# Mask of maxima on VectorE, lists moved, first experts' transfers without index bounds

### What does this kernel compute?

```python
x = x + tanh(g_xattn[0]) * L0_xattn(layernorm(x), ctx, ctx, mask, ...)
x = x + tanh(g_ffn[0]) * L0_ffn(layernorm(x), ...)     # 32 experts, top 8, capacity 256
x = x + tanh(g_xattn[1]) * L1_xattn(layernorm(x), ctx, ctx, mask, ...)
x = x + tanh(g_ffn[1]) * L1_ffn(layernorm(x), ...)     # 8 experts, top 2
...
def L0_xattn(q, k, v, attention_mask, ...):
    scores = einsum('bhqd,bhkd->bhqk', wq, wk) / sqrt(Dh)
    scores = where(causal, scores, mask_value)
    scores = scores + attention_mask[:, None, None, :]
    att = softmax(scores, axis=-1)
    out = einsum('bhqk,bhkd->bhqd', att, wv)
```

### Which lines change?

The 128x128 mask of the maxima becomes one of 128x512, and VectorE adds it while it takes the maximum, one instruction for each head and query tile; it writes the sum back over the scores. The maxima now come with their own sign, so the first split negates them. Batch 0's maxima are spread over all 64 steps of the iteration ahead of it, and its first shift rows are sent by ScalarE's queue, not by SyncE's. The lists of batches 6 and 7 get a bank of the scores; batch 6's one-hot work moves from steps 1 to 26 to steps 30 to 37, batch 7's from the same to steps 1 to 8. In the first experts the gathers and the accumulating stores give no bound for the index, and the first expert's weights are transposed ahead of its rows.

```diff
@@ -107,7 +107,7 @@
     c.hide_st = sb(c, ctx, "hide_st", [P, P], BF16)
-    c.hide_max = sb(c, ctx, "hide_max", [P, P], BF16)
+    c.hide_max = sb(c, ctx, "hide_max", [P, S], BF16)
     c.gates = sb(c, ctx, "gates", [P, 4])
@@ -196,7 +196,7 @@
     pool.affine_select(out=c.hide_max[:, :], in_=c.hide_max[:, :], compare_op=ALU.is_ge, fill=HIDDEN,
-                       base=0, pattern=[[-1, P]], channel_multiplier=1).then_inc(c.tables, 1)
+                       base=S - P, pattern=[[-1, S]], channel_multiplier=1).then_inc(c.tables, 1)
     pool.wait_ge(c.tables, 2)
@@ -209,8 +209,7 @@
     3: ("k", 2, 0, 0, 0), 4: ("k", 2, 0, 1, 0), 17: ("shift", 0, 1, 0, 1),
-    18: ("list", -2, 0, 0, 0), 20: ("list", -2, 0, 1, 0), 25: ("list", -2, 0, 2, 0), 28: ("list", -2, 0, 3, 0),
-    8: ("o", -1, 3, 0, 1), 9: ("k", 2, 1, 0, 0), 11: ("n", -1, 0, 0, 1), 12: ("k", 2, 1, 1, 0), 13: ("n", -1, 1, 0, 1),
+        8: ("o", -1, 3, 0, 1), 9: ("k", 2, 1, 0, 0), 11: ("n", -1, 0, 0, 1), 12: ("k", 2, 1, 1, 0), 13: ("n", -1, 1, 0, 0),
     15: ("p", -1, 0, 0, 0), 16: ("p", -1, 0, 1, 0), 19: ("p", -1, 1, 0, 1), 21: ("p", -1, 1, 1, 1),
@@ -225,7 +224,10 @@
 SCATTER_AT = {6: (0, 4), 23: (4, 8), 30: (8, 20), 43: (20, 32)}
-ONE_HOT_AT = (1, 4, 6, 7, 9, 10, 12, 14, 19, 20, 21, 22, 23, 24, 25, 26)
+ONE_HOT_AT = {6: (30, 30, 31, 31, 32, 32, 33, 33, 34, 34, 35, 35, 36, 36, 37, 37),
+              7: (1, 1, 2, 2, 3, 3, 4, 4, 5, 5, 6, 6, 7, 7, 8, 8)}
+LIST_AT = {6: (32, 34, 36, 38), 7: (2, 4, 6, 8)}
+ENLIST_AT = {6: 38, 7: 9}
 
@@ -443,6 +445,10 @@
             return mxb[i % N_MX], N_MAX * n + i - N_MX + 1
+
+        def filling(u):
+            share = STEPS - BEHIND
+            return range(share * u // STEPS, share * (u + 1) // STEPS)
 
@@ -576,8 +582,6 @@
                     stack(nn, 0)
-                if nxt == 0:
-                    shift(nxt, 0)
                 if prev is not None:
...
@@ -701,11 +705,6 @@
                                                  start=i == NT and ii == 0, stop=ii == i - 1)
-                elif kind == "list":
-                    pe.wait_ge(s["lo_rdy"], 4 * (b - LISTED) + part + 1)
-                    for k in range(8):
-                        done = pe.matmul(out[:, N_HI * part:N_HI * (part + 1)], lo1[part % 2][:, k, :], hv[part % 2][:, k, :],
-                                         start=k == 0, stop=k == 7)
                 else:
@@ -713,6 +712,17 @@
                     done.then_inc(full[kind], 1)
+
+            def list_(b, part):
+                n = b - LISTED
+                if part == 0:
+                    wait(pe, evac["list"], n)
+                    pe.wait_ge(s["st_free"], N_SCORE * B)
+                pe.wait_ge(s["lo_rdy"], 4 * n + part + 1)
+                for k in range(8):
+                    last = pe.matmul(stb[0][:, N_HI * part:N_HI * (part + 1)], lo1[part % 2][:, k, :], hv[part % 2][:, k, :],
+                                     start=k == 0, stop=k == 7)
+                last.then_inc(full["list"], 1)
 
@@ -732,9 +742,7 @@
                     last = pe.matmul(out, qst[par][0:rows_used, h, qt * P:(qt + 1) * P], kst[par][0:rows_used, h, 0:nk],
-                                     start=True, stop=not causal)
-                    if causal:
-                        last = pe.matmul(out[:, nk - P:nk], c.identb[:, :], c.hide_max[:, :], start=False, stop=True)
+                                     start=True, stop=True)
                 last.then_inc(s["max_full"], 1)
@@ -807,19 +815,24 @@
                         maxima(cur, u + STEPS - BEHIND)
-                    if u >= BEHIND and nxt is not None:
+                    if u >= BEHIND and nxt is not None and (nxt or layer):
                         maxima(nxt, u - BEHIND)
+                    if nxt == 0 and not layer:
+                        for first_u in filling(u):
+                            maxima(0, first_u)
                     for call, at in enumerate(sorted(VALUE_CALLS)):
...
                             values(cur, (u - at) // 16, call)
+                    if layer == 0 and LISTED <= it - 2 < B and u in LIST_AT[it - 2]:
+                        list_(it - 2, LIST_AT[it - 2].index(u))
                     if u in TRIPS:
...
                             keep({"n": 10, "p": 10 * (t == 0), "y": 90 * (t == 0), "lg": 10}.get(kind, 0), mxb[0])
-                        if item(it, k) is not None and (kind != "list" or layer == 0 and item(it, k) >= LISTED) and (kind not in FRONT or item(it, k) > 0):
+                        if item(it, k) is not None and (kind not in FRONT or item(it, k) > 0):
                             trip(kind, item(it, k), t, part)
@@ -917,6 +930,11 @@
                 act.activation(m3T[hf][:, :], bank_of("shift", hf)[0:3 * HALF, :], ACT.Copy).then_inc(evac["shift"], 1)
+                if n == 0 and hf == 0:
+                    act.wait_ge(evac["shift"], 1)
+                    for r in range(3):
+                        act.dma_start(qst[0][ROW_SHIFT + r:ROW_SHIFT + r + 1, 0:HALF, :],
+                                      m3T[0][HALF * r:HALF * (r + 1), :]).then_inc(s["shift_in0"], 16)
 
@@ -992,12 +1010,11 @@
                 dve.wait_ge(s["max_full"], N_MAX * n + MAX_NO[u] + 1)
-                (h, qt, _), *others = MAX_BANKS[u]
-                if others and others[0][1] == qt:
-                    last = dve.tensor_reduce(nmx[:, qt, h:h + 2], got[:, 0:2 * k_to(qt)].rearrange("p (h k) -> p h k", h=2),
-                                             AX.X, ALU.max, negate=True)
-                else:
-                    for h, qt, at in MAX_BANKS[u]:
+                for h, qt, at in MAX_BANKS[u]:
+                    if causal:
+                        last = dve.tensor_tensor_reduce(got[:, at:at + k_to(qt)], got[:, at:at + k_to(qt)], c.hide_max[:, S - k_to(qt):S],
+                                                        op0=ALU.add, op1=ALU.max, scale=1.0, scalar=HIDDEN, accum_out=nmx[:, qt, h:h + 1])
+                    else:
                         last = dve.tensor_reduce(nmx[:, qt, h:h + 1], got[:, at:at + k_to(qt)], AX.X, ALU.max, negate=True)
@@ -1009,13 +1026,20 @@
                     dve.wait_ge(link, at)
-                cast = dve.tensor_copy(m3[hf][:, :, r, :], nmx[:, :, heads])
+                if causal and r == 0:
+                    cast = dve.tensor_scalar(m3[hf][:, :, r, :], nmx[:, :, heads], -1.0, None, ALU.mult)
+                else:
+                    cast = dve.tensor_copy(m3[hf][:, :, r, :], nmx[:, :, heads])
                 if r == 2:
...
                     dve.wait_ge(link, at + 1)
-                    dve.tensor_tensor(nmx[:, :, heads], nmx[:, :, heads], m3[hf][:, :, r, :], ALU.subtract).then_inc(link, 1)
+                    if causal and r == 0:
+                        dve.scalar_tensor_tensor(out=nmx[:, :, heads], in0=nmx[:, :, heads], scalar=-1.0, in1=m3[hf][:, :, r, :],
+                                                 op0=ALU.mult, op1=ALU.subtract).then_inc(link, 1)
+                    else:
+                        dve.tensor_tensor(nmx[:, :, heads], nmx[:, :, heads], m3[hf][:, :, r, :], ALU.subtract).then_inc(link, 1)
 
...
@@ -1233,12 +1257,17 @@
                         maxima(cur, u + STEPS - BEHIND)
-                    if u >= BEHIND and nxt is not None and u - BEHIND in MAX_BANKS:
+                    if u >= BEHIND and nxt is not None and (nxt or layer) and u - BEHIND in MAX_BANKS:
                         maxima(nxt, u - BEHIND)
+                    if nxt == 0 and not layer:
+                        for first_u in filling(u):
+                            if first_u in MAX_BANKS:
+                                maxima(0, first_u)
                     if layer == 0 and done is not None and done >= LISTED:
-                        if u in ONE_HOT_AT:
-                            one_hot(done, ONE_HOT_AT.index(u) // 4, ONE_HOT_AT.index(u) % 4)
-                        if u == 29:
+                        for no, at in enumerate(ONE_HOT_AT[done]):
+                            if at == u:
+                                one_hot(done, no // 4, no % 4)
+                        if u == ENLIST_AT[done]:
                             enlist(done)
@@ -1477,8 +1506,7 @@
 
-            def turn(e):
-                par = e % 2
+            def turn_rows(e):
                 pe.wait_ge(rows_in[e % N_ROW], 16 * TILES * (e // N_ROW + 1))
...
                 last.then_inc(s["x_full"], 1)
+
+            def turn(e):
+                par = e % 2
+                if e > 0:
+                    turn_rows(e)
                 pe.wait_ge(weights_in[par], 80 * (e // 2 + 1))
...
             turn(0)
+            turn_rows(0)
             for e in range(E0):
@@ -1555,10 +1589,14 @@
         def _(dve):
-            def evac(e):
+            def evac_rows(e):
                 dve.wait_ge(s["x_full"], e + 1)
...
                 dve.tensor_copy(xT[e % 2][:, :, :].rearrange("p c s -> p (c s)"), x_b[:, :]).then_inc(s["x_evac"], 1)
+
+            def evac(e):
```

(12 more changed lines are left out.)

### What does the profiler show before the change?

One profiled execution on the slowest core, in us unless ns is written; L12 is line 12 of the kernel. 1 busy time (PEld: TensorE's weight loads), 2 busy tenths in 40 slices (PEclk: granted clock), 3 DMA queues, 4 the chain that ended last, 5 costly groups with the idle time before them and its releaser, 6 DMA issues. The chain is left out here.

```text
span 1958.0 us, 31351 instructions
## 1 busy us (share of the span) xinstructions
PE 1784.8 (91%) x11109; PEld 1094.3 (56%) x11109; DVE 1006.0 (51%) x2638; ACT 887.7 (45%) x1684; POOL 788.7 (40%) x772
## 2 busy tenths in 40 slices
PE   7799999999858999588999999999967999999997
PEld 5456656665547777443344444433344766766675
DVE  4656666677556444238677777777521222212211
ACT  4466666665603222155777778766731111111110
POOL 4211667766626777531114124211133134433323
PEclk9999999999969999799999999999988999999999
DMA  5554555643317887444333343231132133333314
GB/s 163 164 180 152 149 162 151 178 109 117 113 44 188 167 176 166 80 142 134 110 107 111 103 131 106 81 119 52 55 104 93 21 80 87 85 81 83 73 29 133
DMA packets 210331, 224.10 MB, mean 114 GB/s; under 512 B 40048, under 2 KB 200818, under 8 KB 209511
## 3 DMA queue, kind: packets, MB, share of 16 engines
q1 hardware_dynamic: 176490, 177.54, 30.1%
q0 software_dynamic: 33408, 44.69, 12.1%
q10 hardware_dynamic: 288, 0.00, 0.0%
HBM read 156.14 MB, written 87.06 MB: 124 GB/s over the span
## 5 line engine op out<-in xcount | busy, mean ns | idle before, releaser
L1001 DVE TENSOR_REDUCE nmx<-mxb 128x1 f32<-128x512 f32 (+2 forms) x866 | 502.2, 609 | 249.6 <-PE mxb L737 128.5
L838 ACT ACTIVATE pt<-stb 128x512 f32<-128x512 f32 x832 | 474.0, 600 | 247.7 <-PE stb L753 120.6
L734 PE MATMUL mxb<-kst,qst 96*128 96x512 bf16 (+2 forms) x986 | 318.4, 344 | 18.3 <-DVE nmx L1001 14.7
L753 PE MATMUL stb<-qst,kst 99*128 99x512 bf16 (+4 forms) x1024 | 326.7, 342 | 5.8 <-DMA qst<-m3T 3.3
L769 PE MATMUL ob<-pt,va 128*32 128x512 f32 (+3 forms) x2048 | 219.4, 523 | 2.5 <-ACT pt L838 1.7
L753 PEld LDWEIGHTS stb<-qst,kst 102*128 102x128 bf16 (+1 forms) x1024 | 99.4, 98 | 214.4 <-ACT pt L838 130.7
L1358 POOL DMA_INDIRECT slots<-number,place x192 | 189.3, 986 | 58.6 <-issue 58.5
L1328 POOL TENSOR_TENSOR qk<-qk,parts 128x512 f32<-128x512 f32 x60 | 68.5, 1165 | 314.2 <-ACT qk L877 204.4
L1897 POOL DMA_INDIRECT x_after_l<-e_y,e_token x56 | 87.2, 1558 | 242.7 <-DVE e_y L1862 229.3
L734 PEld LDWEIGHTS mxb<-kst,qst 99*128 99x128 bf16 (+1 forms) x986 | 96.7, 98 | 118.1 <-DVE nmx L1001 58.1
L1650 POOL DMA_INDIRECT x_after_l<-e_y,token x64 | 102.5, 1601 | 50.4 <-DMA x_after_l<-e_y,token 23.2
(11 more groups left out here) (280 smaller groups left out, 3013.9 us busy)
## 6 DMA issues: line engine op xcount, KB each, us to landing
kst<-qk_parts SPq DMA_DIRECT2D x384, 64.0 KB, 2.3
qst<-qk_parts SPq DMA_DIRECT2D x384, 64.0 KB, 2.3
qk_parts<-parts SPq DMA_DIRECT2D x14, 1536.0 KB, 6.5
rows<-rows SPq DMA_DIRECT2D x15, 1060.0 KB
crow<-in_ctx SPq DMA_DIRECT2D x16, 512.0 KB, 4.0
x_after_l<-xres SPq DMA_DIRECT2D x16, 512.0 KB, 3.3
e_gu_nat<-in_L_ffn_gate_up_proj SPq DMA_DIRECT2D x64, 128.0 KB
qst<-in_L_ffn_w SPq DMA_DIRECT2D x8, 1024.0 KB, 6.7
```

The costliest lines, as they stand in the source:

```text
L734: last = pe.matmul(out, qst[par][0:rows_used, h, qt * P:(qt + 1) * P], kst[par][0:rows_used, h, 0:nk], start=True, stop=not causal)
L753: last = pe.matmul(bank[:, to:to + S - q_from(kt)], kst[par][0:ROWS, h, kt * P:(kt + 1) * P], qst[par][0:ROWS, h, q_from(kt):S], start=Tru ...
L838: act.activation(pt[:, slot(b, u), q0:S], stb[no % N_ST][:, q0:S], ACT.Exp, scale=SCALE).then_inc(s["st_free"], 1)
L1001: last = dve.tensor_reduce(nmx[:, qt, h:h + 1], got[:, at:at + k_to(qt)], AX.X, ALU.max, negate=True)
```

### How fast was the old version?

| | before |
|---|---|
| measured time, median | 1957.07 us |
| profiled execution | 1959.72 us |
| its span | 1958.0 us |
| TensorE busy | 1784.8 us (91%) |
| VectorE busy | 1006.0 us (51%) |
| ScalarE busy | 887.7 us (45%) |
| GpSimd busy | 788.7 us (40%) |
| granted TensorE clock, mean | 0.97 |

### What did the forecast say?

The prediction took TensorE to bound the first attention and GpSimd the first experts. Its terms summed as 1957 - 15 (mask) - 4 (start) + 4 (tail) - 9 (first experts) = 1933 us, range 1905 to 1953.

### What happened to the run time?

Change in run time: -0.41%.

The changed kernel takes 1950.63 us (median of 6 runs, 1948.52 to 1953.29) against 1957.92 us before (median of 6, 1954.91 to 1960.56): a ratio of 0.9959, 95% interval 0.9945 to 0.9972, that is 7.3 us less. The forecast was 1933 us, with a range of 1905 to 1953: the time lies inside the range, near its upper end, but the gain is under a third of the 24 us that were forecast.

The account below looks back on a forecast made before the run.

Parts of the forecast that it names:

- The mask: First attention: removing 492 mask matmuls frees at most 28 us of TensorE; waits take part back, leaving 15 us gained.
- The rest is untouched: Everything outside the first attention's mask, start and tail and the first experts: no change in time, no term given.
- The tail: End of the first attention: batch 6's later one-hot work and lists hold TensorE, fillers delay the last transposes; 4 us lost.
- The first experts: First experts, bound by GpSimd: transfers without index bounds save an estimated 0.07 us on each of 128, 9 us.
- The start: Start of the first attention: spreading batch 0's maxima and sending the shift from ScalarE's queue fill holes, 4 us gained.
- The rival: First attention: combined add-and-maximum at half the reduction's rate makes VectorE the bound, about 2020 us; slower given 0.10.

### Why was the prediction wrong?

The forecast was 1933 us, 24 us less than before; 7.3 us were gained. The main cause of what was gained is the index bounds in the first experts: with them taken off alone the kernel took 1948.9 us, 9.1 less than before and at least as much as the whole change brought. The rest of the change, taken together, costs about as much as it gives. What failed is the largest term, the mask, together with the assumption that nothing else moves.

- **The mask, forecast -15 us: this step failed, in its size.** The argument was that TensorE sets the pace of the first attention, so that 28 us of matmuls go and waits take about half of it back. With the mask moved alone the kernel took 1953.6 us, 4.4 less. From batch 0's last output to batch 7's the whole change gained 1.6 to 2.9 us in its own profile, in which TensorE ran at half clock for 10 us, and 4 to 6 in two variants with less of that. TensorE was full, but GpSimd was too: its scatters, subtractions, gaps and waits added up to 122.6 of 123.2 us over two batches. I had estimated 54 of 60 us for it and left out its waits for ScalarE, 6.5 us a batch, which it can't fill because its order is fixed. In each batch with scatters of the changed kernel ScalarE waited 2.7 us for GpSimd's subtraction and TensorE then 1.3 us for ScalarE. With half of the scatters left out both waits were gone, the period was 60.4 us with the change and 62.7 without, and the stretch of batches 0 to 7 was 388.8 us with the change for 400.7. Of these 11.9 us, 4.8 are a loss of the kernel before, which took 395.9 us with all its scatters; so the mask is worth 7 to 12 us when GpSimd is out of the way. Even then it was less than 3.6 us a batch, as TensorE waited 1.75 us a batch for VectorE's maxima and 0.8 for a bank. (Two readings were off by little: the row that the forecast read gives TensorE 48.8 of 50 us busy, not 48.9, and 20 mask matmuls that write a bank of another name were not counted, so 29 us of matmuls went and not 28.)
- **"The rest is untouched": this step failed, by 6 us.** One number in the table of steps moves the second half of the normalised outputs' transposes from work bank 1 to bank 0, and the table serves both attentions. In the second one TensorE then waited 0.9 us a batch until ScalarE had emptied the bank of the keys, and the period rose from 70.1 to 71.2 us. With that number put back alone the kernel took 1944.6 us, 6.1 less than the change, and the second attention 644.6 us for 652.3. I had read the line in the diff and given it no term.
- **The tail, forecast +4 us: held, at +4.8 us.** The last list matmuls of batch 6 kept TensorE from the 90 fillers, and these from the last transposes, whose rows had been ready for 10.8 us. With the lists at their old steps the stretch was 7.0 us shorter. That the last list matmul would start near 556 us was wrong, it started at 547.8; but the stretch from the last output to the last transposes grew by 4.9 us all the same, 27.2 for 22.3.
- **The first experts, forecast -9 us: the size held** (-9.1 alone), the split did not, so the agreement is partly luck. I had charged 0.07 us to each of 128 transfers, a guess that no row of before stood behind. The gathers did lose 0.07 us each, the stores lost nothing on GpSimd; instead a store completed about half a us earlier, which shortened GpSimd's waits in the last four experts by 2.3 us. Some 1.6 us of the mean gain of 8.7 are not explained.
- **The start, forecast -4 us: held, at about -5 us.** Batch 0's first output was evacuated at 97.4 us on average for 104.1, but two of the four profiles with the old order were already 4 us late at GpSimd's first subtraction. Counted from that subtraction it is 79.0 us for 83.9. With the same granted clock, 0.86 from 50 to 100 us, it is 84.4 us in one profile of the old order and 78.8 to 80.0 in three of the new. TensorE's wait for the shift rows, 2.3 to 3.8 us in the four profiles with the old order, is in none of the four with the new; the spreading and the shift's new queue were not run by themselves, so the share of each is open. The rest of batch 0's outputs took 37.4 us for 39.1, also with the mask moved alone: these 1.7 us are the mask's.
- **The rival**, an addition with a maximum at half the reduction's rate, did not come: 702 ns for 688. Splitting the pairs and reading the accumulator brought VectorE from 41.0 to 44.1 us a batch, less than I had allowed.

The terms as read from the table sum up: -4.9 at the start, -1.7 in the rest of batch 0, -2 to -4 between the batches, +4.8 at the tail, -8.7 in the first experts and +6.7 in the second attention (both means of the kernels with and without the part of the change that acts there); -6 to -8 against 7.3 us less as measured.

### What carries over to other kernels?

Where two engines were full, taking work from one gave little, here 4.4 us for 29 us of matmuls; add up an engine's busy time, its issue gaps and the waits that its fixed order can't fill, and compare the sum with the period before you trust the one that looks fullest. Every number in a shared table of banks and steps is a change of its own, in every stage that reads the table. An instruction that waits for data, put ahead of fillers in an in-order engine, delays what stands behind the fillers by both. And before a difference between two profiles is given to an edit, compare what the edit can't reach: here 4 us of one start were lost before any changed instruction, and the granted clock of one stretch ranged from 0.80 to 0.93.

### What did the runs show of the hardware?

Taking the bound off an indirect gather of 128 rows shortened GpSimd's part from 1.04 to 0.97 us. Off an accumulating store of 128 rows it left GpSimd's part at 1.55 us, but the store completed 0.5 us earlier (a wait of 2.5 us for 3.0). The gap of 0.30 us between two transfers stayed.

The Trainium skill, "DMA: Bandwidth & Descriptors", section "Latency and other measured facts", gives about 1 us to the first byte of a transfer that GpSimd starts and puts it down to GpSimd's own work; the gathers' part on GpSimd agrees with 0.97 to 1.04 us, and the accumulating stores' takes 1.55 to 1.64.

Adding a mask while taking the maximum cost little more than the maximum alone: 702 ns for 688 at 512 keys of fp32 in PSUM, and a second instruction of 140 ns that reads the accumulator.

Relieving an engine made a kernel slower in one stretch: with half of GpSimd's scatters left out, the batch period of the kernel before was 62.7 us for 61.6, and batches 0 to 7 took 4.8 us more. The kernel took 1970.6 us against 1961.5, but part of that lies at the start, where no scatter runs. The period comes with a wait of 1.2 us of TensorE for VectorE; that a late engine can keep two others out of each other's way is a reading of it that was not tested.
